# Row maxima of two attention heads in one VectorE reduction over both score banks

### Which function is being tuned?

```python
scores = jnp.einsum('bhqd,bhkd->bhqk', q, k) / math.sqrt(HD)
scores = jnp.where(causal, -jnp.inf, scores)
attn = jax.nn.softmax(scores, axis=-1)
out = jnp.einsum('bhqk,bhkd->bhqd', attn, v)
...
xs = (jnp.moveaxis(delta, -1, 0), jnp.moveaxis(Bm, -1, 0), jnp.moveaxis(Cm, -1, 0), jnp.moveaxis(u, -1, 0))
_, ys = jax.lax.scan(step, state0, xs)   # state = state * dA + (d_t * u_t) * B_t
...
x = x + attention;  x = x + scan;  x = x + experts
```

### What does the change do?

Banks 2 and 3 become the two halves of one PSUM tensor `pair`. One reduction over `pair[:, :, 0:w]` replaces two reductions over `w` columns each. It waits for the scores of both heads and signals both maxima together.

```diff
-        bank = [whole.enter_context(nc.psum_tensor(f"bank{i}", [P, 512], F32)) for i in range(8)]
+        bank = [whole.enter_context(nc.psum_tensor(f"bank{i}", [P, 512], F32)) for i in range(2)]
+        pair = whole.enter_context(nc.psum_tensor("pair", [P, 2, 512], F32))
+        bank += [pair[:, i, :] for i in range(2)]
+        bank += [whole.enter_context(nc.psum_tensor(f"bank{i}", [P, 512], F32)) for i in range(4, 8)]
...
                 def row_max(n):
                     w = (n % STEPS // HG + 1) * P
-                    v.wait_ge(s_sc, n + 1)
-                    v.tensor_reduce(nmx[:, n % STEPS:n % STEPS + 1], SC[n % 2][:, 0:w], AX.X, ALU.max, negate=True).then_inc(s_nmx, 1)
+                    v.wait_ge(s_sc, n + 2)
+                    v.tensor_reduce(nmx[:, n % STEPS:n % STEPS + 2], pair[:, :, 0:w], AX.X, ALU.max, negate=True).then_inc(s_nmx, 2)
...
                     if n % 2 == 0 and 0 <= n < LAST:
                         row_max(n)
-                        row_max(n + 1)
```

More of the change, by code:

```diff
@@ L107, in build @@
         s_slots = sem("s_slots")
-        bank = [whole.enter_context(nc.psum_tensor(f"bank{i}", [P, 512], F32)) for i in range(8)]
-        mixer_phase(nc, sem, bank, cst, x_d, ctx_d, cst_d, par_d, wqkv_d, wo_d, inw_d, xpw_d,
+        bank = [whole.enter_context(nc.psum_tensor(f"bank{i}", [P, 512], F32)) for i in range(2)]
+        pair = whole.enter_context(nc.psum_tensor("pair", [P, 2, 512], F32))
+        bank += [pair[:, i, :] for i in range(2)]
+        bank += [whole.enter_context(nc.psum_tensor(f"bank{i}", [P, 512], F32)) for i in range(4, 8)]
+        mixer_phase(nc, sem, bank, pair, cst, x_d, ctx_d, cst_d, par_d, wqkv_d, wo_d, inw_d, xpw_d,
                     dtw_d, gate_d, bc_d, slots0_d, slots_d, xn_d, out_d, counts, slot, entry, s_slot, s_slots)
@@ L125, in fill_slots, with mixer_phase @@
                                 in_=entry[:, t, k, :], in_offset=None).then_inc(s_slots, 16)
-def mixer_phase(nc, sem, bank, cst, x_d, ctx_d, cst_d, par_d, wqkv_d, wo_d, inw_d, xpw_d,
+def mixer_phase(nc, sem, bank, pair, cst, x_d, ctx_d, cst_d, par_d, wqkv_d, wo_d, inw_d, xpw_d,
                 dtw_d, gate_d, bc_d, slots0_d, slots_d, xn_d, out_d, counts, slot, entry, s_slot, s_slots):
```

### Where does the old version spend its time?

The page is one execution under the profiler, slowest core; times in us unless marked ns, Lnnn a source line. Parts: engine busy times, 40 slices in busy tenths (PEclk is TensorE's granted clock), DMA queues, the critical chain, the costliest instruction groups (busy, mean ns, idle before and its releaser), DMA issues. The chain is left out here.

```text
span 2250.8 us, 37400 instructions
## 1 busy us (share of the span) xinstructions
PE 1940.8 (86%) x12520; PEld 1510.6 (67%) x12521; DVE 1161.1 (52%) x1905; ACT 912.3 (41%) x2053; POOL 1255.7 (56%) x1177
## 2 busy tenths in 40 slices
PE   4788888878888678887763989999999999999998
PEld 1355454554545545455532889999999999999997
DVE  3157757776667766676653324344444444444442
ACT  1245454553635436454521323233334333343332
POOL 0187666765678656787854555444444444444443
PEclk9978899978989789896775999999999999999999
DMA  3255445453444534434513445455555555555543
GB/s 116 67 183 183 148 147 183 132 175 127 146 164 134 167 122 149 142 115 159 194 41 117 112 66 130 78 115 115 113 113 113 151 117 110 121 129 136 116 81 57
DMA packets 128797, 286.10 MB, mean 127 GB/s; under 512 B 18128, under 2 KB 18256, under 8 KB 125152
## 3 DMA queue, kind: packets, MB, share of 16 engines
q1 hardware_dynamic: 93120, 208.04, 28.1%
q0 software_dynamic: 35568, 76.70, 18.6%
HBM read 238.18 MB, written 47.84 MB: 127 GB/s over the span
## 5 line engine op out<-in xcount | busy, mean ns | idle before, releaser
L379 POOL TENSOR_TENSOR hC<-hst,cn 128x512 f32<-128x512 f32 x256 | 330.4, 1291 | 242.2 <-DVE hst L620 204.8
L620 DVE TENSOR_TENSOR_SCAN hst<-bank,dBu 128x512 f32<-128x512 f32 x256 | 309.7, 1213 | 85.8 <-ACT bank L438 46.1
L372 POOL TENSOR_TENSOR dBu<-du,bn 128x512 f32<-128x512 f32 x256 | 330.8, 1292 | 6.9 <-DVE du L714 6.9
L1440 PE MATMUL bank<-xh,w1h 128*128 128x256 f32 (+1 forms) x1728 | 276.0, 282 | 6.0 <-issue 6.0
L1440 PE MATMUL bank<-xl,w1h 128*128 128x256 f32 (+1 forms) x1728 | 276.1, 282 | 0.0
L1388 DVE TENSOR_TENSOR a<-bank,silu 128x256 f32<-128x256 f32 (+1 forms) x216 | 91.3, 422 | 357.9 <-ACT silu L1313 357.9
L1440 PE MATMUL bank<-xh,w1l 128*128 128x256 f32 (+1 forms) x1728 | 275.2, 281 | 0.0
L1255 POOL DMA_INDIRECT out<-y,gone x142 | 228.6, 1610 | 56.3 <-issue 41.9
L1440 PEld LDWEIGHTS bank<-xh,w1h 128*128 128x128 f32 (+1 forms) x1728 | 234.9, 181 | 14.7 <-issue 10.0
L1440 PEld LDWEIGHTS bank<-xh,w1l 128*128 128x128 f32 (+1 forms) x1728 | 231.9, 180 | 0.0
L1440 PEld LDWEIGHTS bank<-xl,w1h 128*128 128x128 f32 (+1 forms) x1728 | 231.3, 180 | 0.0
(11 more groups left out here) (166 smaller groups left out, 3272.0 us busy)
## 6 DMA issues: line engine op xcount, KB each, us to landing
bn<-bc_scratch SPq DMA_DIRECT2D x256, 256.0 KB, 3.4
cn<-bc_scratch SPq DMA_DIRECT2D x256, 256.0 KB, 3.8
raw<-in_w SPq DMA_DIRECT2D x18, 1408.0 KB
wqkv<-in_wqkv SPq DMA_DIRECT2D x16, 768.0 KB, 6.5
raw<-in_w SPq DMA_DIRECT2D x18, 512.0 KB
xa<-in_x SPq DMA_DIRECT2D x4, 1024.0 KB, 8.1
xb<-in_x SPq DMA_DIRECT2D x4, 1024.0 KB, 7.0
out<-xb SPq DMA_DIRECT2D x4, 1024.0 KB, 6.1
```

The costliest lines, as they stand in the source:

```text
L372: pool.tensor_tensor(dBu[:, n % RU, :], du[:, e, :], bn[:, n % BR, :], ALU.mult).then_inc(s_dBu, 1)
L379: pool.tensor_tensor(hC[:, n % RH, :], hst[:, n % RD, :], cn[:, n % BR, :], ALU.mult).then_inc(s_hC, 1)
L620: v.tensor_tensor_scan(hst[:, n % RD, :], DA[n % 2][:, :], dBu[:, n % RU, :], 0.0, ALU.mult, ALU.add).then_inc(s_scan, 1)
L1440: ins = pe.matmul(dst, wp[par][:, k, off + o:off + o + m], xp[:, k, :], start=(i == 0), stop=(i == 3 * NK - 1))
```

### How fast was the old version?

| what | before |
| --- | --- |
| median of 3 runs | 2253.67 us |
| profiled execution, its own time | 2252.52 us |
| its span in the trace | 2250.8 us |
| DVE busy | 1161.1 us, 52%, 1905 instructions |
| ACT busy | 912.3 us, 41% |
| POOL busy | 1255.7 us, 56% |
| PE busy | 1940.8 us, 86% |
| row maxima (L613) | 256 operations, first at 110.1 us, last at 1140.6 us |
| exponentials (L448) | 256 operations, first at 110.4 us, last at 1141.4 us |
| idle time of ACT before L448, until a row maximum | 104.5 us, 66 times |
| idle time of PE before the mask matmuls of the next scores (L924), until an exponential | 8.0 us, 8 times |

### What was predicted before the run?

The prediction took the mixer phase to be paced by a ring of short waits between TensorE, VectorE and ScalarE, with no engine full. Its terms, 7 + 4 - 3, gave about 8 us more: 2261 us, between 2246 and 2277 us.

### What happened to the run time?

New time over old: 1.0096, so slower.

The kernel with the change takes 2273.61 us (median of four runs, 2267.59 to 2275.04) against 2251.13 us before: a ratio of 1.0096, with a 95% interval of 1.0080 to 1.0112. It is slower by some 22 us.

What follows compares the result with a forecast made beforehand.

Steps and rivals of the forecast that it cites:

- within half a per cent: Outcome class for the whole kernel: time within 0.5% of before, chance 0.48, against 0.15 for faster and 0.37 for slower.
- The time of the joint operation: On VectorE, one maximum over both heads should take 1.22 us at 512 columns and 0.41 us at 128.
- The delay of the exponentials: On ScalarE, the first exponential needs both maxima: 0.34 us later on the mean, 60 waits, about 20 us.
- A third of it reaches the end: Mixer phase: ScalarE's waits for TensorE swallow most of the exponentials' 20 us delay; 7 us lengthen the kernel.
- The wait for both heads' scores, 4 us: VectorE's 40 waits for scores grow by up to half of 1.13 us, 11 us in all; a third counts.
- VectorE's 0.06 us per pair, counted as 3 us gained: One maximum instead of two saves VectorE about 8 us over 128 pairs; a third reaches the end.
- the ring: Mixer phase: short waits between TensorE, VectorE and ScalarE set the pace, the row maximum's being a small part.

### Why was the prediction wrong in size?

The way was right, the size was not: 8 us slower had been forecast, 22 us were measured, and within half a per cent had been given the largest chance. The main cause of the loss is that the first exponential of each pair now waits for both maxima: that wait alone, put into the kernel before, cost 12 of the 22 us. The step that failed is that most of this delay would be swallowed by ScalarE's waits for TensorE. The rest, some 10 us, goes with a lower clock of TensorE, for which the sum had no term; no run isolated it. Point by point:

**The time of the joint operation: right. The delay of the exponentials: right in its sum, partly by luck.** 1.22 and 0.41 us were expected for the joint operation at 512 and 128 columns, and 1214 and 407 ns measured. The delay had been put at 0.34 us for each of 60 waits, 20 us in all. Taking for each of the 128 pairs the time from the start of its scores to the end of its second exponential, the sum was 506.4 us before and 526.6 us after: 20.2 us more. But 82 pairs, not 60, had their first exponential later by over 0.1 us, and by less each: at 512 columns the median was 0.21 us, where 0.54 had been put down. And some 5.6 us of the 20.2 are the score matmuls themselves, which took 123.7 us in all instead of 118.1.

**"A third of it reaches the end": too small. This is the step that failed.** A kernel with the old two reductions, in which only the first exponential waits for both maxima, took 2266.44 us against 2253.97: 0.52%, about 12 us, where 7 had been put down. That is 5 of the 14 us by which the forecast fell short. The row maximum lies behind the scan on VectorE and ahead of the exponentials on ScalarE; both run in program order. The exponentials that start late hold up the decay of the scan and the copies of transposed probabilities that stand behind them on ScalarE, and the copies hold up TensorE's products of probabilities and values. Waits of TensorE for these copies, 109 to 1165 us: before, with the first exponential late alone, with the change, and with the joint operation over half the columns:

```profile
PE bank L951 <- ACT probT L456: 21.9, 18, 3.8
PE bank L951 <- ACT probT L456: 28.9, 18, 5.0
PE bank L953 <- ACT probT L459: 28.6, 18, 4.0
PE bank L953 <- ACT probT L459: 22.2, 18, 3.8
```

The 286.1 us that ScalarE waited for TensorE were no slack to hide in: with the first exponential late alone they did not shrink but came to 289.9 us, and with the change to 300.7 us. The reverse test agrees: the joint operation over half the columns, which brings the first exponential back to about its old place, ran at 0.9981 of the time before (it also frees VectorE for 36 us).

**The wait for both heads' scores, 4 us: too large.** With that wait alone the kernel took 1.0005 of the time before (0.9996 to 1.0015). The reduction started 1.21 us after the scores instead of 1.16 us; half of the matmuls' 1.13 us had been feared, but the two heads run side by side.

**VectorE's 0.06 us per pair, counted as 3 us gained: wrong.** When the joint operation waits for scores of 512 columns it starts at the earliest 1.27 us after them, where two reductions with the same wait start after 1.20 us. It is 0.065 us shorter and starts 0.07 us later, so it ends at the same time. Even the half-width operation, which saves VectorE 36 us, gained only 4 us. And with 32 columns fewer in each head, one operation and two separate ones with the same waits lost the same, 0.36% and 0.37%. This error and the one before nearly cancel, 3 us of gain that did not come and some 3 us of cost too many; so of the 14 us that were missing some 9 are left for the next point.

**What the sum did not have: TensorE's clock.** At the place shown here a longer wait is followed by a slower TensorE. Timeline of the changed kernel, 616 to 623 us:

```profile
616.74 0.60 PE L974 MATMUL bank<-cst,hC 128*128 128x128 f32 x4
619.48 0.86 PE L953 MATMUL bank<-probT,vg 128*32 128x128 f32 x24 [2.14 <-ACT probT L459]
620.27 0.28 PE L926 MATMUL pair<-maskb,identb 128*128 128x128 bf16 x2
620.49 2.01 PE L932 MATMUL pair<-qk 32*128 32x512 f32 x4
```

TensorE waits 2.14 us for a copy from ScalarE, and the score matmuls behind it take 2.01 us. At the same pair of the kernel before:

```profile
609.09 0.86 PE L951 MATMUL bank<-probT,vg 128*32 128x128 f32 x24 [1.28 <-ACT probT L456]
609.88 0.28 PE L924 MATMUL bank<-maskb,identb 128*128 128x128 bf16 x2
610.10 1.13 PE L930 MATMUL bank<-qk 32*128 32x512 f32 x4
```

There it waited 1.28 us and the same matmuls took 1.13 us. With only the first exponential made late it waited 1.74 us, and they still took 1.13 us:

```profile
616.65 0.86 PE L951 MATMUL bank<-probT,vg 128*32 128x128 f32 x24 [1.74 <-ACT probT L456]
617.45 0.28 PE L924 MATMUL bank<-maskb,identb 128*128 128x128 bf16 x2
617.66 1.13 PE L930 MATMUL bank<-qk 32*128 32x512 f32 x4
```

The granted clock of the changed kernel in the stretches before and at those matmuls (columns: window, its length, then the busy time of TensorE and the other engines, the granted clock, the share and rate of the DMA):

```profile
614.00:617.20 3.20, 2.96 (x21) 1.80 (x19) 1.47 (x2) 1.55 (x4) 2.50 (x2) 1.00 0.49 149
617.20:620.40 3.20, 1.06 (x28) 0.71 (x26) 3.10 (x6) 2.86 (x7) 0.59 (x1) 1.00 0.47 164
620.40:622.60 2.20, 2.20 (x7) 0.61 (x6) 1.92 (x3) 0.06 (x1) 2.12 (x3) 0.54 0.00 0
```

TensorE was busy for 1.06 of 3.20 us, and then the clock fell from 1.00 to 0.54, that is to the level of 1.2 GHz for nearly all of the stretch. The Trainium skill, page "TensorE: Matmul & The Clock Gate", Part 1, puts it as "the default state is throttled, and activity releases the throttle"; the fall after a stretch of little work agrees with that here.

Over whole kernels the larger losses go with a lower clock. The table takes the means of all runs for the clock, and the sum of delays (from one trace each, as above) against the kernel before. "Late" means that the first exponential waits for both maxima; "all waits" that the reduction also waits for the scores of both heads, as it does in all rows with 32 columns fewer and on the change's tensor:

| kernel | pairs later, sum us | loss | granted clock |
| --- | --- | --- | --- |
| before | - | - | 0.912 |
| joint, half the columns | -2.2 | -0.19% | 0.915 |
| both scores awaited only | 1.6 | 0.05% | 0.912 |
| two late reductions, 32 columns fewer | 16.3 | 0.37% | 0.913 |
| joint, 32 columns fewer | 16.2 | 0.36% | 0.912 |
| first exponential late only | 22.9 | 0.52% | 0.912 |
| two late reductions, all waits | 20.8 | 0.45% | 0.910 |
| the same on the change's tensor | 22.2 | 0.70% | 0.907 |
| the change, two sets of runs | 20.2, 20.2 | 0.96%, 1.06% | 0.907, 0.904 |

With the clock about as before (0.910 to 0.913), a delay of 16 to 23 us costs 0.36 to 0.52%. The sets that lost more, 0.70 to 1.06%, had 0.904 to 0.907. The relation is loose: among the first four runs of the change, one took 2267.59 us at 0.905 and one 2274.92 us at 0.911. TensorE's busy time was 12.7 and 14.9 us higher in the two traces of the change and 0.1 us lower with the first exponential late alone, but also 11.1 us higher with two late reductions and all waits, which lost 0.45%.

What the clock is worth can be estimated from the traces' record of it. From the first scores to the last exponential TensorE had 1.2 GHz for 292.7 us before, for 314.1 and 324.0 us in the two traces of the change, and for 289.7 us with the first exponential late alone. Take the 128 stretches from one pair's scores to the next and compare each with the same stretch of another trace: where 1 us more was spent at 1.2 GHz, the stretch was longer by about 0.27 us (straight-line fits against the kernel before: 0.25 to 0.31; between the two traces of the change itself: 0.28). By this estimate, of the 21.1 us that the change adds to this part about 6 go with the clock and 15 do not; with the first exponential late alone the part is 13.9 us longer, and again 15 us do not go with the clock. In the second trace of the change it is 10 and 11 of 20.7 us, and for two late reductions on the change's tensor 3 and 12 of 14.8 us. The parts without the clock are uncertain by some 5 to 7 us each (one standard error), so they are alike.

So about half of the loss is shown by a run that changes nothing else, the late first exponential. The other half goes with the lower clock: in these traces the change lost 7 us more than the late exponential alone (21.1 against 13.9), and the estimate gives the clock about as much. That the clock is the cause was not isolated, since a stretch that is longer for another reason can also bring more time at the low clock; and why the full joint operation falls into it more often than two reductions with the same waits stays open.

### What carries over to other kernels?

Before merging two operations that feed two in-order consumers, ask when the first consumer can start: a merged operation delivers its first result with its last. Here 0.06 us of VectorE time was bought with a first maximum that came up to 0.54 us later, in a ring where no engine is full, and here that delay counted more than the busy time. The long wait on the other side of the ring was no slack; to know how much of a delay reaches the end, make only that wait late and time it, which took one line here.

### What did the runs show of the hardware?

- A VectorE reduction over two PSUM banks, when it waits for scores, started at the earliest 1.27 us after them at 512 columns; a reduction over one bank with the same wait started after 1.20 us (the shortest of 32 in each trace).
- Two separate reductions in a row overlap: two of 679 ns took 1.29 us together, so the joint one of 1214 ns saves 0.065 us and not the whole fixed part of some 140 ns that 679 ns at 512 columns and 275 ns at 128 give.
- The score matmuls of two heads, each on 32 partitions, ran side by side, with starts 6 to 8 ns apart in the trace of before: waiting for both instead of the first moved the reduction by 0.04 to 0.05 us, of 1.13 us for all.
